# Which PSUM banks the two gate products of a scan tile go to

## What was changed

For tiles 2 and up the first half of z goes to `wk[:, 1]`, after the convolution of half 1 has been read from it, and the second half to `wk[:, 0]`, after the convolution of half 0 has been read. ScalarE reads both convolutions before it reads the first half of z. TensorE issues both products of z one after the other, ahead of the sums of state 2, and the waits that guarded `brep` for z are gone. Tiles 0 and 1 keep their banks and ScalarE's order.

```diff
         def z_bank(n, h):
-            return y_ps if (n, h) == (0, 1) else z_of[side(n)][h]
+            if n > 1:
+                return wk[:, 1 - h, :]
+            return y_ps if (n, h) == (0, 1) else z_of[n][h]
...
             def z(n, h):
                 pe.wait_ge(s_xn, n + 1)
                 if n > 1:
-                    pe.wait_ge(s_u, 2 * n + h)
-                if h == 0 and real(n - 2):
-                    pe.wait_ge(s_p, 2 * spreads(n - 2, 3))
-                    pe.wait_ge(s_dutc, 2 * (n - 1))
-                    pe.wait_ge(s_pd, n - 1)
+                    pe.wait_ge(s_u, 2 * n + h + 1)
...
                 if p == 3:
                     pe.wait_ge(s_pd, n + 1)
-                if p == 3 and real(n + 2):
-                    pe.wait_ge(s_sz, 2 * (n + 2) + 1)
-                elif p == 3 and real(n + 1):
-                    pe.wait_ge(s_dutc, 2 * (n + 1))
...
                 if real(i + 2):
                     conv(i + 2, 0)
                     z(i + 2, 0)
+                    z(i + 2, 1)
                 add_states(i, 2)
-                if real(i + 2):
-                    z(i + 2, 1)
                 replicate_b(i, 3)
                 add_states(i, 3)
...
             def silu_all(n):
                 silu_c(n, 1)
-                silu_z(n, 0)
+                if n < 2:
+                    silu_z(n, 0)
                 silu_c(n, 0)
+                if n > 1:
+                    silu_z(n, 0)
                 silu_z(n, 1)
```

## The computation

```python
xz = xn @ W_in.T
xin, z = jnp.split(xz, 2, axis=-1)
xc = causal_conv(xin, conv_w) + conv_b      # 4 taps, 256 channels
u = jax.nn.silu(xc)
dt, Bm, Cm = jnp.split(u @ W_xproj.T, [dt_rank, dt_rank + d_state], axis=-1)
delta = jax.nn.softplus(dt @ W_dt.T + b_dt)
A = -jnp.exp(A_log)                         # 256 channels x 16 states
def step(h, xs):
    d_t, B_t, C_t, u_t = xs
    h = jnp.exp(d_t[..., None] * A) * h + (d_t * u_t)[..., None] * B_t[:, None, :]
    return h, jnp.einsum('bdn,bn->bd', h, C_t)
y = (ys + u * D) * jax.nn.silu(z)
return y @ W_out.T
```

## Where the time went without the edit

| | us |
|---|---|
| median of 3 runs | 2090.88 |
| lowest and highest | 2085.42 and 2105.15 |
| profiled execution, its own time | 2103.37 |
| profiled execution, span of core 0 (the slowest) | 2101.6 |

### Profiler output for the unedited kernel

How to read it: one execution, slowest core, us unless ns; L and a number is a source line. 1 busy time by engine, 2 the same in 40 slices (tenths; PEclk the granted TensorE clock), 3 DMA queues, 4 the chain that set the end, 5 groups by cost and what they waited for, 6 DMA issues and landing times.

```text
span 2101.6 us, 33542 instructions; the slowest of 8 cores (2069.9 to 2101.6 us)
## 1 busy us (share of the span) xinstructions
PE 1756.6 (84%) x11988; PEld 617.6 (29%) x11988; DVE 1923.0 (92%) x1623; ACT 1771.3 (84%) x2874; POOL 1550.9 (74%) x434
## 2 busy tenths in 40 slices
PE   4678888787888888888888878887876799999998
PEld 2233333233333333333333333333332212222221
DVE  4699999999999999999999999999999698889996
ACT  1688999999888888888889998899986289999998
POOL 3399999999999999999999999999999300000000
PEclk9799999999987778777999998899997899999999
DMA  6656655767665555656666566566664311000001
GB/s 211 174 140 160 153 144 146 162 153 160 166 148 140 145 142 148 154 139 145 149 163 149 142 158 150 146 158 164 160 156 120 106 27 32 12 12 12 12 12 17
DMA packets 146725, 262.15 MB, mean 125 GB/s; under 512 B 21776, under 2 KB 22256, under 8 KB 146560
## 3 DMA queue, kind: packets, MB, share of 16 engines
q1 hardware_dynamic: 142208, 253.84, 48.9%
q0 software_dynamic: 3488, 5.83, 1.7%
q10 hardware_dynamic: 864, 0.34, 0.1%
HBM read 211.68 MB, written 48.23 MB: 124 GB/s over the span
## 4 chain that ended last, share of the span: by engine, by line
PE 41%; DVE 29%; issue 15%; ACT 12%; DMA 1%; POOL 1%; SPq 1%; DVEq 0%; POOLq 0%; ACTq 0%
DVE arena L1433 16%; DVE arena L1444 9%; PE ps L856 7%; PE ps L870 5%; PE ps L686 4%; PE ps L569 4%; PE ps L660 4%; PE ps L879 2%; ACT turned L1059 2%; PE ps L557 2%; PE ps L584 2%; PE ps L670 2%; ACT ps L1068 1%; PE ps L609 1%; PE ps L553 1%
## 5 line engine op out<-in xcount | busy, mean ns | idle before, releaser
L1246 POOL TENSOR_TENSOR arena<-arena 128x2048 f32<-128x2048 f32 x255 | 1061.0, 4180 | 47.9 <-DVE arena L1433 47.1
L1444 DVE TENSOR_TENSOR_SCAN arena<-ps,carried,arena 128x512 f32<-128x512 f32 x512 | 613.4, 1260 | 7.7 <-DVE arena L1412 6.9
L1433 DVE TENSOR_TENSOR_SCAN arena<-arena,carried,ps 128x512 f32<-128x512 f32 x508 | 607.6, 1258 | 7.6 <-PE ps L660 7.4
L1262 POOL TENSOR_TENSOR arena<-arena 128x2048 f32<-128x2048 f32 (+1 forms) x128 | 471.4, 3683 | 29.0 <-DMA arena<-du_d 29.0
L686 PE MATMUL ps<-arena 128*32 128x512 f32 x2048 | 323.3, 724 | 153.6 <-ACT ps L1015 104.1
L1068 ACT ACTIVATE ps<-arena,a_neg 128x512 f32<-128x512 f32 x512 | 348.8, 686 | 102.0 <-DVE arena L1433 93.4
L1277 POOL DMA_DIRECT2D out<-arena x16 | 14.0, 875 | 434.7 <-ACT arena L1198 434.7
L1031 ACT ACTIVATE arena<-arena,a_neg 128x512 f32<-128x512 f32 x512 | 326.4, 708 | 4.0 <-DMA arena<-delta_d 3.6
L1187 ACT ACTIVATE arena<-ps,b2t 128x1024 f32<-128x1024 f32 x256 | 271.8, 1117 | 28.6 <-PE ps L856 28.3
L1550 DVE SCALAR_TENSOR_TENSOR arena<-arena,neg_p 128x2048 f32<-128x2048 f32 x127 | 292.9, 2345 | 1.5 <-PE ps L856 1.5
L569 PE MATMUL ps<-xnf,w_conv 128*128 128x512 f32 x512 | 242.0, 617 | 0.6 <-DVE xnf L1360 0.6
(11 more groups left out here) (176 smaller groups left out, 1937.3 us busy)
## 6 DMA issues: line engine op xcount, KB each, us to landing
arena<-du_d SPq DMA_DIRECT2D x252, 256.0 KB, 4.7
arena<-delta_d SPq DMA_DIRECT2D x252, 256.0 KB, 5.5
arena<-c_d SPq DMA_DIRECT2D x256, 128.0 KB, 3.1
arena<-b_d SPq DMA_DIRECT2D x256, 64.0 KB, 3.5
delta_d<-arena SPq DMA_DIRECT2D x32, 512.0 KB, 4.5
du_d<-arena SPq DMA_DIRECT2D x32, 512.0 KB, 5.2
arena<-in_x SPq DMA_DIRECT2D x16, 512.0 KB, 17.0
xr<-in_x SPq DMA_DIRECT2D x32, 256.0 KB, 2.7
```

The lines of the kernel that those rows point to most:

```text
L1246: nc.gpsimd.tensor_tensor(hc[at % CR], H[at % HR], c, ALU.mult).then_inc(s_ch, 1)
L1262: nc.gpsimd.tensor_tensor(dBu[at % BR][:, 0:count, :], durep[:, 4 * half:4 * half + count, :], b, ALU.mult).then_inc(s_po, 1)
L1433: V.tensor_tensor_scan(H[2 * at % HR][:, e, :], dA[at % DR][:, e, :], four[:, e, :], carried[:, m, e:e + 1], ALU.mult, ALU.add).then_inc(s ...
L1444: V.tensor_tensor_scan(H[(2 * at + 1) % HR][:, e, :], four[:, e, :], dBu[at % BR][:, e, :], carried[:, m, e:e + 1], ALU.mult, ALU.add).the ...
```

## Forecast, written ahead of the run

VectorE and GpSimd were taken to bound the loop. 0.9 us in each of some 21 tiles (19 us) plus 3 us in 9 stalling tiles made 22 us more, less a little for scatter: 2110 us, 8 in 10 between 2091 and 2127.

## On the chip

Run time went up by 4.0%.

| | before | after |
|---|---|---|
| median of 8 runs, us | 2093.82 | 2175.23 |
| lowest and highest, us | 2084.28 and 2163.65 | 2172.95 and 2241.86 |
| profiled execution, its own time, us | 2103.37 | 2176.85 |
| profiled execution, span of the slowest core, us | 2101.6 | 2175.1 |

The kernel became slower: ratio 1.0399, 95% interval 1.0365 to 1.0433. Runs in which cores of one die had a lower clock than the others are left out of the ratios, here and in the experiments; they are the highest times of the table.

The account below looks back on a forecast made before the run.

Parts of the forecast that it names:

- what bounds the loop, and the direction: Tile loop: VectorE and GpSimd, almost without gaps, set about 48 us a tile; slower by over 1% had chance 0.49.
- the stall from the order: Before VectorE's product with replicated B: queue z, z, sums, B ends near 1063.8, so VectorE idles about 1.5 us.
- at 1.0 to 1.1 us each: TensorE's queue after 1059.73: z, z, sums and B were each taken to last this long.
- 0.6 us a tile given back: VectorE's later wait for the normalisation: GpSimd catches up during the stall, so part of that wait goes, 0.6 us.
- the tiles at the lower clock: 9 tiles already stalling before B's product, 13.8 us in all: TensorE's full queue grows 0.3 us each, 3 us.
- The way to the other side: GpSimd paces the loop, VectorE's stall only moves its idle time, slow-clock tiles' stalls go with the dropped wait: 2080 us.

Follow-up runs that it names:

- the sums first: The kernel after, with the sums of state 2 put back ahead of both products of z: median 2130.29 us, ratio to before 1.0166.

## Afterwards

### Why the prediction was wrong

**The outcome and its cause.** The kernel went from 2093.82 to 2175.23 us, ratio 1.0399; 2110 us was forecast, with 2127 as the upper end. The cause is that TensorE's product that replicates B for the last pair of units reaches VectorE late in every tile. It stands behind both products of z and the sums of state 2, and the products of z can start only when ScalarE has read the convolutions from the two work banks. VectorE stood idle for it 84.8 to 100.7 us over the kernel, 1.5 to 14.0 before, by core. Half of that stall is this order, and half is that the pair of z ran at half clock. With B's product and the sums put ahead of both z, banks and ScalarE's order as changed, the wait occurred once (1.3 to 2.0 us) and the kernel took 2094.59 us (one run).

**Right: what bounds the loop, and the direction.** VectorE and GpSimd run almost without gaps, so a stall of VectorE lengthens the tile. It did: 3.30 us of stall made tiles of 51.2 us out of 47.8, and GpSimd's wait for VectorE's scans grew from 47.9 us (core 0) to 120.3 (core 3). The forecast gave slower by over 1% a chance of 0.49 only.

**Right: the stall from the order, about 1.5 us a tile.** It was read off the queue z, z, sums, B behind the release by ScalarE, at 1.0 to 1.1 us each. (By the rows themselves it is 1.6 to 1.7: B's end near 1063.8 against VectorE ready at 1062.12 to 1062.20.) With the gap before z filled by two unneeded products the granted clock stayed at 1.00, the stall was 1.64 us and the tile 49.5 us.

**Wrong, and the main miss: "at 1.0 to 1.1 us each".** These were durations at full clock, from a tile in which TensorE had no gap there. The change itself opens one: with the sums moved behind z, TensorE has nothing to do for 2.35 us until ScalarE has read the first convolution. The granted clock behind that gap was 0.50 in most tiles and the pair of z took 3.61 us instead of 1.96. That is 1.65 us a tile, half of the stall. With the gap filled, the cores of die 0 took 2121.1 us in the median instead of 2171.5: some 50 us of the loss is this one effect. Two tiles of the kernel after agree: the gap was 2.35 us in them too, but the clock was 1.00 behind it, the pair took 1.96 us and the stall was 1.65.

The trace before showed that this had to be reckoned with, though not that it would happen here. The kernel before ran the first z (from 1057.31) and the sums (from 1058.33) in just that gap. And elsewhere in the tile its granted clock was 0.50. A window of core 0 before, with the clock as the third figure from the end, and a row of its timeline:

```profile
1068.00:1069.00 1.00, 0.54 (x1) 0.00 (x0) 1.00 (x2) 0.95 (x3) 1.00 (x1) 0.50 1.08 217
```

```profile
1071.62 3.39 PE L686 MATMUL ps<-arena 128*32 128x512 f32 x16 [3.08 <-ACT ps L1015]
```

The clock was 0.90 from 1067 to 1068 and 0.50 from 1068 on, so it fell while TensorE was still at work, half a microsecond before the gap of 3.08 us began at 1068.54. It was still 0.50 from 1073 to 1074, and the 16 matmuls of the sums took 3.39 us, where 8 take 1.07 at full clock. The prediction took the work out of the gap before z and went on reckoning with durations at full clock.

**Wrong: 0.6 us a tile given back.** The idea was that GpSimd catches up during the stall and that VectorE's later wait for the normalisation shrinks. Nothing was given back in a tile. On core 1 that wait is 0.59 to 0.60 us in the 47.8 us tiles before (from 1202 us on) and 0.59 in the 51.2 us tiles after. Its total there fell from 32.8 to 28.7 us in 30 waits, mostly because six tiles before, at the lower clock, had 1.07 each. The wait ends a chain of TensorE and ScalarE steps; that its own length, and not GpSimd's lag, sets it is what this suggests, but no run tested it.

**Nearly right for each, but not what counted: the tiles at the lower clock.** For the 9 tiles of core 0 that already stalled before, 0.3 us more each was taken. Seven of the nine stalls lie between 600 and 1015 us, where its granted clock was 0.81 for most of the time and the tiles took 49.8 to 53.6 us; a steady one took 51.2 us with a stall of 2.03 us. In the kernel after, core 3 had tiles at 0.81 as well: a steady one (596.16 to 647.83) took 51.7 us with a stall of 2.46, so 0.4 to 0.5 us more. The miss lies in the other tiles. The cores of the kernel after that had no such stretch (0 and 1) took 51.2 us in every traced tile, as long as the low-clock tiles before. The Trainium skill, TensorE: Matmul & The Clock Gate, Part 1, tells of a peak-current limit that takes a whole die to 13/16 of the clock; the level of 0.81 agrees, but not the whole die: before, from 670 to 710 us, it was 0.81 on cores 0 and 1 and 1.00 on cores 2 and 3 of the same die, which had no stretch at 0.81 at all.

The stalls and the low-clock tiles also say why the median grew by 81 us and not by 102, which 31 stalls of 3.3 us would give: the slowest core before already had 13.8 us of stall and eight tiles of 49.8 to 53.6 us at the lower clock, while core 3 (2071.1 us) had two stalls, of 2.1 us together. Against that core, core 1 after (2165.0 us) lost 94 us.

**The way to the other side** was that the stall would only move VectorE's idle time, and that dropping the guard on B's bank would relieve the slow tiles. Neither happened: VectorE's other waits did not shrink by the new stall, and the stalls before B's product, 14.0 us at most on any core before, grew in the tiles at the lower clock too. How much of them the guard itself had cost was not measured.

### What to carry to other kernels

A bank that costs one wait can still be worth it if it lets an engine work while another is busy: the old bank of z let TensorE make z before ScalarE had read anything. When products are moved behind a release, put ahead of them in program order whatever another engine is waiting for and does not need the release; here moving B's product and the sums to the front brought the time back to within 1% of the kernel before, so in that order the new banks were no worse than the old, and no better. And when a change opens a gap on TensorE, reckon what stands behind the gap at the lower clock level too, and look for where the next gap is, since removing one can make the clock fall at another.

### What the runs showed of the hardware

A gap of 2.35 us was followed by a granted clock of 0.50 in almost every tile of core 1 (median duration of the z matmuls 1061 ns there, 593 with the gap filled), and by 1.00 in two tiles of core 3, so the length of the gap alone does not decide it. Gaps of 0.53, 1.33 and 1.34 us at or near that place were followed by 1.00. The tiles and the clock can lock together: the tiles were 51.2 us long one after another in the kernel after, 49.7 and 49.3 in turn with the gap filled, and 50.5 and 48.5 in turn with the sums first, where the half clock hit the product of the variance in the long tiles. The gap before that product was 1.25 us in the short tile, with no loss of clock behind it, and 2.23 us in the long one. What sets which of the tiles is hit was not tested. The level of 0.81 came and went within the kernel, on some cores of a die and not on the others (cores 0 and 1 but not 2 and 3 before).
